# Decoder block: the first unit's program written anew, with the keys' projection first and the first rotation on VectorE

## The diff under test

The keys' and values' projection comes first, and its matmuls start part by part as the four parts of the first tokens are split. The first tokens are loaded as four parts instead of at once; the loads are issued in order of use, with a semaphore for each of the first ones, and tokens of the last two batches are loaded after the first moves and the next step's weights. The first unit's rotation and low parts of queries, and the sum of its keys' rotation, go from GpSimd to VectorE; the low parts of the second batch's tokens go from VectorE to GpSimd. The first unit's keys are moved ahead of its queries. ScalarE computes the first exponentials before, not after, the high part of the second unit's keys. The loop over steps keeps its order; its counts of semaphores follow.

```diff
@@ -604,6 +604,8 @@
         x_in = [sem(f"x_in{b}") for b in range(B)]
         const_in = sem("const_in")
         raw_in = sem("raw_in")
+        first_in = {what: sem(f"first_{what}") for what in ("kv", "q0", "q1")}
+        x0_in = [sem(f"x0_in{k}") for k in range(KT)]
         zeroed = sem("zeroed")
         consts = sem("consts")
         x_hi = sem("x_hi")
@@ -683,7 +685,7 @@
 
 
 
-        M0_BEFORE = ["even", "odd", "kv", "vT", "kv", "even"]
+        M0_BEFORE = ["kv", "even", "odd", "vT", "kv", "even"]
 
 
         M0_ORDER = [["odd", "vT", "kv", "even"]] * HALF
@@ -748,17 +750,8 @@
             if what[0] == "o":
                 return g * 5 + ((4 if is_step(g, STEPS - 1) else 7) + int(what[1]))
             if is_step(g, 0):
-                return ["q0", "q1", "kv"].index(what) + 1
+                return ["kv", "q0", "q1"].index(what) + 1
             return g * 5 + (["kv", "q0", "q1"].index(what) - 1)
-
-        def prologue(x_part, step):
-
-            at = 0
-            for j, what in enumerate(M0_BEFORE[:-1]):
-                for t in range([4, 1, 1, 1, 1][j]):
-                    x_part(at)
-                    at += 1
-                step(j + 1, what, 1 if j == 4 else 0)
 
         def x_later(g, b, h):
 
@@ -871,14 +864,22 @@
                         src = (wq_t if what[0] == "q" else wo_t)[w, :, D * j:D * (j + 1)]
                     sp.dma_start(raw[:, slot, :], src).then_inc(raw_in, 16)
 
-            load_weights(0, 0, ["q0", "q1"])
-            sp.dma_start(y[:, 0:QT, :], x_t[0].rearrange("p (k l) -> p k l", k=KT)).then_inc(x_in[0], 16)
-            load_weights(0, 0, ["kv"])
+            def first_weights(what):
+                src = wkv_t[0, :, :] if what == "kv" else wq_t[0, :, D * int(what[1]):D * (int(what[1]) + 1)]
+                sp.dma_start(raw[:, weight_tiles(what)[0], :], src).then_inc(first_in[what], 16)
+
+            def load_xt(b):
+                sp.dma_start(y[:, b * QT:(b + 1) * QT, :], x_t[b].rearrange("p (k l) -> p k l", k=KT)).then_inc(x_in[b], 16)
+
+            first_weights("kv")
+            for k in range(KT):
+                sp.dma_start(y[:, k, :], x_t[0, :, L * k:L * (k + 1)]).then_inc(x0_in[k], 16)
+            first_weights("q0")
+            first_weights("q1")
+            sp.dma_start(sin_k[:, :], sin_k_t).then_inc(const_in, 16)
             sp.dma_start(cos_sb[:, :], cos_t).then_inc(const_in, 16)
             sp.dma_start(sin_sb[:, :], sin_t).then_inc(const_in, 16)
-            sp.dma_start(sin_k[:, :], sin_k_t).then_inc(const_in, 16)
-            for b in range(1, B):
-                sp.dma_start(y[:, b * QT:(b + 1) * QT, :], x_t[b].rearrange("p (k l) -> p k l", k=KT)).then_inc(x_in[b], 16)
+            load_xt(1)
 
             def load_x(b):
 
@@ -909,12 +910,13 @@
                         sp.dma_start(f32(q_st[HF * k:HF * (k + 1), h, :]),
                                      q_tmp[HF * h:HF * (h + 1), t, :]).then_inc(q_moved_last, 16)
 
+            move_k(0, 0)
             move_q(0)
-            move_k(0, 0)
+            sp.wait_ge(w_lo, w_count(0, "q1"))
+            load_weights(1, 0, ["q0", "q1", "kv"])
             load_x(0)
-
-            sp.wait_ge(w_lo, w_count(0, "kv"))
-            load_weights(1, 0, ["q0", "q1", "kv"])
+            for b in range(HALF, B):
+                load_xt(b)
             sp.wait_ge(scored, 1)
             move_k(1, 1)
             load_x(1)
@@ -1037,7 +1039,7 @@
                 if isinstance(u, int) and u == 1:
                     pool.wait_ge(k_lo, 1)
                     rope_k(pool, u)
-                elif not (isinstance(u, int) and u == 0):
+                else:
                     pool.wait_ge(o_los, (u - 2) * 2 + 1)
                     rope_k(pool, u)
                 pool.wait_ge(k_prod, (u + 1) * 3)
@@ -1087,13 +1089,14 @@
                 pool.tensor_tensor(o_lo[:, buf, p, :], o_sum[:, :], f32(o_hi[:, buf, p, :]),
                                    ALU.subtract).then_inc(o_los, 1)
 
-            for what in ("q0", "q1", "kv"):
+            for what in ("kv", "q0", "q1"):
                 low_weights(0, what)
-            rotate_q(0)
-            low_q(0)
-            for u in range(2):
-                rotate_k(u)
-                low_k(u, u)
+            pool.wait_ge(x_lo, KT)
+            for t in range(KT, 2 * KT):
+                low_x(t)
+            low_k(0, 0)
+            rotate_k(1)
+            low_k(1, 1)
 
             def body(g, half):
                 first = is_step(g, 0)
@@ -1213,11 +1216,14 @@
 
                 later = not is_step(g, 0)
                 if what[0] == "o":
-                    act.wait_ge(raw_in, g * 80 + (80 if is_step(g, STEPS - 1) else 128))
+                    act.wait_ge(raw_in, g * 80 + (32 if is_step(g, STEPS - 1) else 80))
                     if later:
                         act.wait_ge(m1_full, m1_fill(g, 0, "out3 early"))
                 else:
-                    act.wait_ge(raw_in, g * 80 + (16 if later else 48))
+                    if later:
+                        act.wait_ge(raw_in, g * 80 - 32)
+                    else:
+                        act.wait_ge(first_in[what], 16)
                     if later and what != "kv":
                         act.wait_ge(m0_full, m0_fill(g - 1, 0, "odd"))
                     elif later:
@@ -1280,26 +1286,29 @@
 
             def x_part(t):
                 b, k = divmod(t, KT)
-                act.wait_ge(x_in[b], 16)
+                if b == 0:
+                    act.wait_ge(x0_in[k], 16)
+                else:
+                    act.wait_ge(x_in[b], 16)
                 if b >= HALF and k == 0:
                     act.wait_ge(m0_full, m0_fill(HKV - 2, 1, "odd") if b == HALF else m0_fill(HKV - 1, 0, "odd"))
                 act.activation(xT_hi[:, b % HALF, k, :], y[:, t, :], ACT.Copy).then_inc(x_hi, 1)
 
-            def step(fill, what, u):
-                if what == "odd":
-                    high_q(0, (0, 1))
-                elif what == "kv":
-                    copy_kv(fill, u)
-                elif what == "vT":
-                    high_k(0, 0)
-                    high_v(fill, 0, 0)
-
-            for what in ("q0", "q1", "kv"):
-                high_weights(0, what)
-            prologue(x_part, step)
-            high_k(1, 1)
+            high_weights(0, "kv")
+            for t in range(KT):
+                x_part(t)
+            high_weights(0, "q0")
+            high_weights(0, "q1")
+            copy_kv(1, 0)
+            for t in range(KT, 2 * KT):
+                x_part(t)
+            high_k(0, 0)
+            high_q(0, (0, 1))
+            high_v(4, 0, 0)
+            copy_kv(5, 1)
             for i in range(QT):
                 exp(0, 0, i)
+            high_k(1, 1)
 
             def body(g, half):
                 first = is_step(g, 0)
@@ -1493,7 +1502,7 @@
 
                 to = batch(g, b, half, 2 if what == "out3" else 1)
                 if b == 1 and (is_step(g, 0) or is_step(g, HKV)):
-                    dve.wait_ge(x_in[to], 32)
+                    dve.wait_ge(x_in[to], 16 if to == 0 else 32)
                 dve.wait_ge(m1_full, m1_fill(g, b, what))
                 t = to * QT + int(what[3])
                 dve.tensor_tensor(y[:, t, :], y[:, t, :], m1[:, :], ALU.add).then_inc(m1_read, 1)
@@ -1503,17 +1512,26 @@
                 dve.wait_ge(x_hi, t + 1)
                 dve.tensor_tensor(xT_lo[:, b % HALF, k, :], y[:, t, :], f32(xT_hi[:, b % HALF, k, :]), ALU.subtract).then_inc(x_lo, 1)
 
-            def step(fill, what, u):
-                if what == "kv":
-                    if u == 0:
-                        rope_k(dve, 0)
-                elif what == "vT":
-                    low_v(0, 0)
-                else:
-                    dve.wait_ge(const_in, 48)
-                    rope_q(fill, 0, what)
-
-            prologue(x_part, step)
+            def rotate_first():
+
+                dve.tensor_tensor(q_tmp[:, 0, :], q_tmp[:, 0, :], q_tmp[:, 1, :], ALU.subtract).then_inc(q_rot_even, 1)
+                dve.tensor_tensor(q_tmp[:, 2, :], q_tmp[:, 2, :], q_tmp[:, 3, :], ALU.add).then_inc(q_rot_odd, 1)
+                for k in range(2):
+                    dve.wait_ge(q_hi, k + 1)
+                    dve.wait_ge((q_rot_even, q_rot_odd)[k], 1)
+                    dve.tensor_tensor(q_tmp[:, 2 * k, :].bitcast(F32R), q_tmp[:, 2 * k, :], q_tmp[:, 2 * k + 1, :],
+                                      ALU.subtract).then_inc(q_lo, 1)
+
+            for t in range(KT):
+                x_part(t)
+            dve.wait_ge(const_in, 48)
+            rope_k(dve, 0)
+            dve.wait_ge(k_prod, 3)
+            dve.tensor_tensor(k_tmp[0:HD, 0, :], k_tmp[0:HD, 0, :], k_tmp[0:HD, 1, :], ALU.add).then_inc(k_rot, 1)
+            rope_q(2, 0, "even")
+            rope_q(3, 0, "odd")
+            rotate_first()
+            low_v(0, 0)
             dve.wait_ge(consts, 4)
             dve.wait_ge(set_half, 5)
             for i in range(QT):
```

(23 more changed lines are left out.)

## The program it belongs to

```python
# B, L, D = 4, 512, 512; HQ, HKV, HD = 32, 8, 64, so 4 query heads share a key head
q = rope((x @ Wq.T).reshape(B, L, HQ, HD))
k = rope((x @ Wk.T).reshape(B, L, HKV, HD))
v = (x @ Wv.T).reshape(B, L, HKV, HD)
attn = jnp.einsum('bkgqd,bkld->bkgql', q, k) * HD ** -0.5     # causal mask
p = softmax(where(causal, attn, -inf))
out = jnp.einsum('bkgql,bkld->bkgqd', p, v)
x = layernorm(x + out.reshape(B, L, HQ * HD) @ Wo.T)
x = layernorm(x + smooth_quant_linear(x, fside, ctx))         # an int8 gated expert for each batch
x = layernorm(x + relu(x @ sign(up).T * up_scale) @ sign(down).T * down_scale * output_scale)
# rope: each pair (x1, x2) becomes (x1 * cos - x2 * sin, x1 * sin + x2 * cos)
```

## The kernel as it stood

| what | value |
|---|---|
| time, median of 3 runs | 1414.03 us (1411.48 to 1414.09) |
| the profiled execution's own time | 1410.46 us |
| its span in the trace | 1408.6 us |
| TensorE matmuls (PE) | busy 1293.1 us, 92% of the span |
| VectorE (DVE) / ScalarE (ACT) / GpSimd (POOL) | busy 72% / 64% / 56% |
| shares of the chain that ended last | PE 75%, DVE 9%, ACT 6%, issue 5%, POOL 3%, DMA 1% |
| mean granted TensorE clock | 0.981 of full speed |

### Profiler output for the unedited kernel

One profiled execution on the slowest core, in us unless ns is written; L12 is line 12 of the kernel. 1 busy time (PEld: TensorE's weight loads), 2 busy tenths in 40 slices (PEclk: granted clock), 3 DMA queues, 4 the chain that ended last, 5 costly groups with the idle time before them and its releaser, 6 DMA issues.

```text
span 1408.6 us, 25177 instructions
## 1 busy us (share of the span) xinstructions
PE 1293.1 (92%) x7101; PEld 1075.5 (76%) x7112; DVE 1012.7 (72%) x2491; ACT 904.2 (64%) x2140; POOL 783.6 (56%) x686
## 2 busy tenths in 40 slices
PE   3699999999999999989999999899998898999996
PEld 2578888887888877878887788788776675878784
DVE  3476777777777776888987888778896788965322
ACT  2477667677767776766775766677767764565332
POOL 3555565556555576545764557476661263746453
PEclk9899999999999999999999999999999998999998
DMA  4422222222222223233222222322223602100000
GB/s 176 151 68 71 76 52 60 52 65 54 69 62 71 71 59 90 83 90 83 61 69 61 68 61 53 91 54 68 54 60 121 239 16 75 45 16 30 1 30 30
DMA packets 54853, 98.78 MB, mean 70 GB/s; under 512 B 11744, under 2 KB 13792, under 8 KB 53728
## 3 DMA queue, kind: packets, MB, share of 16 engines
q1 hardware_dynamic: 54752, 97.57, 24.8%
HBM read 51.39 MB, written 4.19 MB: 39 GB/s over the span
## 4 chain that ended last, share of the span: by engine, by line
PE 75%; DVE 9%; ACT 6%; issue 5%; POOL 3%; DMA 1%; ACTq 0%; DVEq 0%; SPq 0%; POOLq 0%
PE m L1828 30%; PE ps_s L1828 9%; PE ps_o L1885 8%; PE m L2105 7%; PE ps_t L1873 7%; PE ps_s L2119 4%; PE ps_t L2119 3%; DVE pT_lo L1538 2%; PE m L1895 2%; ACT pT_hi L1265 2%; ACT probs L1257 1%; DVE o_sum L1490 1%; PE pc L1984 1%; DVE probs L1476 1%; POOL o_lo L1087 1%
## 5 line engine op out<-in xcount | busy, mean ns | idle before, releaser
L1257 ACT ACTIVATE probs<-probs,neg_max 128x128 f32<-128x128 f32 (+3 forms) x512 | 285.3, 559 | 151.8 <-DVE neg_max L1476 151.2
L1538 DVE TENSOR_TENSOR pT_lo<-ps_t,pT_hi 128x512 fp32r<-128x512 f32 (+1 forms) x384 | 220.7, 595 | 143.4 <-ACT pT_hi L1265 141.2
L1476 DVE CUSTOM_DVE_ANT_0 probs<-ps_s,mask 128x128 f32<-128x128 f32 (+3 forms) x512 | 228.2, 482 | 6.6 <-PE ps_s L1828 6.6
L1828 PE MATMUL ps_s<-k_st,q_st 128*128 128x256 f32 (+2 forms) x1024 | 232.3, 349 | 0.4 <-DVE neg_max L1476 0.4
L1873 PE MATMUL ps_t<-ident,probs 128*128 128x128 f32 x1280 | 185.5, 276 | 49.1 <-DVE pT_lo L1538 34.8
L1873 PEld LDWEIGHTS ps_t<-ident,probs 128*128 128x128 f32 x1280 | 146.8, 141 | 74.5 <-DVE pT_lo L1538 44.6
L1265 ACT ACTIVATE pT_hi<-ps_t 128x512 fp32r<-128x512 f32 (+1 forms) x384 | 186.1, 519 | 11.9 <-PE ps_t L1873 8.9
L1087 POOL TENSOR_TENSOR o_lo<-o_sum,o_hi 128x512 fp32r<-128x512 f32 x64 | 81.8, 1279 | 195.0 <-ACT o_hi L1279 194.9
L1885 PE MATMUL ps_o<-pT_hi,v_st 128*128 128x256 f32 (+2 forms) x512 | 168.7, 340 | 0.2 <-DVE o_sum L1484 0.2
L1136 POOL TENSOR_TENSOR hid_lo<-hid,hid_hi 128x512 fp32r<-128x512 f32 x64 | 83.0, 1297 | 133.7 <-ACT hid_hi L1441 133.6
L1885 PE MATMUL ps_o<-pT_lo,v_st 128*128 128x256 f32 (+2 forms) x512 | 155.4, 325 | 0.0
(11 more groups left out here) (249 smaller groups left out, 3064.9 us busy)
## 6 DMA issues: line engine op xcount, KB each, us to landing
q_st<-q_tmp SPq DMA_DIRECT2D x512, 64.0 KB, 2.0
raw<-in_wq_t SPq DMA_DIRECT2D x32, 256.0 KB, 3.0
k_st<-k_st SPq DMA_DIRECT2D x64, 128.0 KB, 2.4
raw<-in_wo_t SPq DMA_DIRECT2D x32, 256.0 KB, 2.9
raw_b<-in_ffn_t SPq DMA_DIRECT2D x10, 512.0 KB, 6.8
y<-in_x_t SPq DMA_DIRECT2D x4, 1024.0 KB, 10.5
raw<-in_wkv_t SPq DMA_DIRECT2D x16, 256.0 KB, 3.8
y<-in_x SPq DMA_DIRECT2D x4, 1024.0 KB, 5.9
```

Source lines behind the costliest of these rows:

```text
L1257: act.activation(probs[:, h % 2, SO[i]:SO[i] + SW[i]], probs[:, h % 2, SO[i]:SO[i] + SW[i]], ACT.Exp, bias=neg_max[:, h % 2, i:i + 1], sca ...
L1476: dve.tensor_tensor_reduce(out=probs[:, h % 2, SO[i]:SO[i] + SW[i]], in0=ps_s[:, i % 2, 0:SW[i]], in1=mask[:, L - SW[i]:L], scale=-SCALE, ...
L1538: dve.tensor_tensor(pT_lo[:, d, :], ps_t[:, (h + k) % 2, 0:P * w].rearrange("p (w c) -> p w c", c=P), f32(pT_hi[:, d, :]), ALU.subtract).t ...
L1828: i = pe.matmul(dst, a, c, start=(j == 0), stop=(j == len(terms) - 1))
```

## A guess before measuring

TensorE was taken to bound the loop, with a chain of waits ahead of it: 1414.0 us, less 14.6 up to the first transposes, plus 1 given back in the first unit, about 1400.4 us; range 1396.5 to 1405.

## On the chip

New time over old: 0.9882, so faster.

| what | before | after |
|---|---|---|
| time, median of 6 runs each | 1412.0 us (1410.12 to 1414.09) | 1395.59 us (1393.39 to 1397.9) |
| the profiled execution's own time | 1410.46 us | 1396.48 us |
| its span in the trace | 1408.6 us | 1394.7 us |

The ratio is 0.9882, with a 95% interval of 0.9867 to 0.9896: 16.4 us less, and between 14.7 and 18.8 us (1412.0 times 0.0104 and 0.0133). The two profiled executions are 14.0 us apart.

The account below looks back on a forecast made before the run.

Parts of the forecast that it names:

- the starting level: Time of the kernel before, from which the forecast subtracted its gain: 1414.0 us.
- the microsecond given back: In the first unit, more loads queued ahead of the second unit's keys and queries were to cost 1 us.
- the stretch up to the first transposes: From the start to the first transposes of probabilities: near 40 us against 54.61, 14.6 us sooner.
- The loop passes an earlier start on: In the loop over units TensorE sets the end, so what is won ahead of it arrives almost whole.
- Loads: At the start of the kernel before, weights and first tokens were said to land together at 9.9 us.
- Projections and first move: Queries' even half from about 12.5 to 17.5 us, odd half to 21.5, first move near 25 instead of 30.07.
- Moves and scores: Scores start once twelve moves are issued and landed: 25 + 7.57 + 2, about 35 us against 45.40.
- Rotation on VectorE instead of GpSimd: Before the first move, rotation and splits avoid slower GpSimd: a reason for 25 instead of 30.07 us, no separate size.
- Exponentials ahead of the second keys: After the first scores, exponentials start with the maxima, not after the second unit's keys; first transposes near 40 us.
- The strongest rival: Last two token batches' loads delay the second unit's moves, TensorE waits past 16 us: about 1417 us; chance of slower 0.02.

## Afterwards

### Why the mechanism was right in the main and the time below the range

The forecast was 1400.4 us with a range of 1396.5 to 1405; the median came at 1395.59, 0.9 us under it. The direction was right and so were most places, the size was short: 13.6 us forecast, 16.4 measured (14.7 to 18.8). The sum was 1414.0 for the kernel before, less 14.6 us up to the first transposes, plus 1 us given back in the first unit. Of the 4.8 us between forecast and median, 2.0 are the starting level and 1.8 the microsecond given back, whose sign was wrong; 1.6 lie beyond the lead that the trace shows; and the stretch up to the first transposes, 14.08 us instead of 14.6, takes 0.5 off.

**The main cause.** The first unit gets to its scores and transposes about 15 us sooner, and the loop passes that on whole. The largest single part tried is how the first loads are issued and waited for. In the kernel before, the queries' weights landed within 2.8 us of their issue at 0.73 and 1.17 us, but ScalarE waited at one count for all three weights, and the keys' weights, queued behind 1 MB of tokens, landed at 9.89 us. With the tokens in four pieces, each load with its own semaphore and the keys' weights behind two tables, and nothing else changed in the old kernel, the first move of queries came at 23.40 us instead of 30.07, the loop ran 7.1 us ahead, and the kernel took 1406.66 us beside 1413.05. With the old loads put back in the new kernel the first move fell back to 30.56 and the kernel took 1401.0 us instead of 1395.59. The rest lies behind the first move: from there to the scores 9.11 us instead of 15.33, and from the scores to the transposes 6.18 instead of 9.21. In the new kernel the keys are moved before the queries, and the second unit's keys are projected during the moves, where the kernel before had the scores wait for that projection until 45.40. Within these 6.2 us, moving the keys first and splitting the second batch's tokens early were not tried apart. With queries projected and moved first the kernel took 1397.95 us: its first move is 3.7 us sooner and the wait behind it 4.1 us longer. So projecting the keys first brings at most a small part of the gain, some 2.5 us if executions with the same clock in these projections are compared.

**The loop passes an earlier start on.** Right. TensorE was busy 29.25 of 30 us in the loop, and the lead at the 7th, 31st and 61st head was 14.85, 14.87 and 14.80 us.

**Loads.** The prediction had weights and first tokens land together at 9.9 us. They did not: what came at 9.9 us was the last of the weights, and ScalarE waited for it. The kernel before has these lines (time from issue to landing in the first two, and then ScalarE's first copy with its wait):

```profile
raw<-in_wq_t SPq DMA_DIRECT2D x2, 256.0 KB, 2.7
raw<-in_wkv_t SPq DMA_DIRECT2D x1, 256.0 KB, 7.8
...
9.91 1.15 ACT L1226 ACTIVATE wqT_hi<-raw 128x512 fp32r<-128x512 f32 x2 [7.91 <-DMA raw<-in_wkv_t]
```

The sum did not use this, but it is where the largest part of the gain lay.

**Projections and first move.** The forecast had the two halves of the queries' projection from 12.5 to 21.5 us and the first move near 25. The trace has 12.68 to 22.39, and 25.24. The split was wrong: the even half took 3.02 us at full clock instead of the 5 taken over from the old start; it came 0.82 us behind the keys' projection, which had run from 6.92 to 11.87. The odd half took 4.62 us at a granted clock of 0.63. With only the exponentials put back behind the second unit's keys, which changes nothing ahead of the first scores, the odd half took 3.07 us, and scores came at 32.59 instead of 34.35. That the first move fitted this execution to 0.3 us is partly luck: the even half was 2 us shorter than forecast, the gap and the odd half together 6.7 us instead of 4.

**Moves and scores.** Right in the wait: twelve moves were issued in 7.53 us, the last took 2.04 to land, and scores started at 34.35 against a forecast of 35. TensorE waited for the move, which the row of the scores names. Scores and the following projection were put at 5 us and took 6.18 to the first transposes, a term that was 1.2 us short.

**Rotation on VectorE instead of GpSimd.** The forecast made it a reason for the early first move. It is a small one: with it back on GpSimd that step took 3.4 us instead of 2.9, and the kernel 1394.26 us.

**Exponentials ahead of the second keys.** Half right. Alone in the old kernel it cut the stretch from scores to transposes from 9.21 to 5.08 us. In the new kernel the second unit's keys are ready early enough that undoing it left 6.22 against 6.18: the stretch is short there through either part, and the two gains don't add.

**The microsecond given back in the first unit.** This is the step that failed, by sign: 1 us was taken off the gain for loads in the queue ahead of the second unit's keys and queries. The queue was indeed fuller, but no wait of the chain led to it. The window of the kernel after from 37 to 62 us, with a DMA share of 0.93:

```profile
37.00:62.00 25.00, 21.37 (x117) 17.47 (x117) 15.91 (x48) 18.01 (x48) 11.80 (x10) 0.97 0.93 286
```

Instead the stretch from the first transposes to the common point of the chain got 0.77 us shorter (45.25 to 44.48). It did so within the first 7.3 us. The stretch of scores and projection up to the first products with the values took 4.08 us instead of 5.18 (from 42.92 after and 56.68 before), at a granted clock of 1.00 instead of 0.76, while the transposes ahead of it took 0.3 us longer; and the DMA engines were full in both kernels there (shares of 1.02 and 0.94). In the kernel before, TensorE had idled 4.16 us for the exponentials just ahead of it, in the new one it had not. The strongest rival, the last two batches' 2 MB holding up the second unit for over 16 us, did not come about: TensorE was busy 21.37 of these 25 us, and no move of the second unit stands in the chain.

**The level, and the width.** The sum started from 1414.0 us, the median of three runs; six gave 1412.0, so the same gain would have been put at 1398.4. (Fifteen later runs of the kernel before had medians of 1413.05 and 1413.53, so this level is itself known to a microsecond or so.) The lead of 14.85 us takes 1412.0 to 1397.2. The remaining 1.6 us are within what executions differ by, and two things are seen in it, which the runs do not split. One is the start: with the exponentials alone put back, and with the rotation alone back on GpSimd, the odd half ran at full clock and the loop led by 16.75 and 16.86 us, which would give about 1395.2. The other is the granted clock in the loop: the trace's lead jumps from 14.8 to 16.9 and back to 13.95 us with stretches at half clock, and the six runs of the new kernel go from 1397.9 us at a mean clock of 0.979 to 1393.39 at 0.984. That is 4.5 us between executions of one program. The range reached 3.9 us below a sum from one trace and left too little room for this.

### What to carry to other kernels

Where a loop is bound by one engine, its fill is worth its full length, and the first thing to look at is when the first operand can be used: issue loads in the order of use, in pieces that can be worked on, each with its own semaphore. Read the start by stretches (to the first move, to the first scores, to the first transposes): a part that shortens a stretch already shortened by another adds nothing, so try each alone and each undone. What a half-idle TensorE takes for its first projections varies from one execution to the next (3.07 and 4.62 us for the same 12 matmuls here); before a microsecond of it is explained, look at the same stretch in another execution.

### What was not expected of the hardware

The same 12 matmuls, the odd half of the first queries' projection, took 3.07 us in one execution and 4.62 in another, of two programs that are the same up to there, after TensorE had idled 1.44 and 2.03 us; the granted clock was 1.00 and 0.63. That is 1.5 us on the path to the first scores. The length of the gap alone does not decide it: with the old loads put back TensorE idled 2.96 us before these matmuls, and they took 3.06 us at 1.00. What does is left open. The Trainium skill, "TensorE: Matmul & The Clock Gate", section "What's actually happening", has it that the array is throttled by default and that activity releases it. The rows agree: the first matmuls of the changed kernel start 0.43 us apart, and those of its even half 0.23 to 0.24, at the levels of 1.2 and 2.4 GHz.

The last step of the keys' rotation, a sum of two tiles in SBUF on VectorE, took 1.71 us in the trace of the changed kernel and 0.68 in that of the kernel with the exponentials put back behind the second unit's keys. In the first GpSimd had begun its subtraction of tokens 0.13 us earlier, in the second 0.02 us later; VectorE's products of a PSUM bank beside the same subtractions took 0.67 to 0.69 in both. The lines of VectorE and GpSimd, of the changed kernel:

```profile
14.62 5.43 POOL L1084 TENSOR_TENSOR xT_lo<-y,xT_hi 128x512 fp32r<-128x512 f32 x4 [2.69 <-ACT xT_hi L1295]
14.75 1.71 DVE L1530 TENSOR_TENSOR k_tmp<-k_tmp 64x512 f32<-64x512 f32 x1
16.38 0.67 DVE L1464 TENSOR_TENSOR q_tmp<-m,cos_sb 128x512 f32<-128x512 f32 x1
```

and of the kernel with the exponentials put back:

```profile
15.14 0.68 DVE L1530 TENSOR_TENSOR k_tmp<-k_tmp 64x512 f32<-64x512 f32 x1
15.16 5.53 POOL L1084 TENSOR_TENSOR xT_lo<-y,xT_hi 128x512 fp32r<-128x512 f32 x4 [2.70 <-ACT xT_hi L1295]
```

The Trainium skill, "SBUF — State Buffer", section "Who interferes with whom", says that a VectorE instruction with two SBUF inputs contends with a GpSimd instruction that reads SBUF, and that whichever issues first blocks the other. The rows agree: 1.0 us lost by being 0.13 us late. That sum stands ahead of VectorE's reading of the even half, for which TensorE waits, and so it made the gap before the odd half 2.03 us instead of 1.44.
